# Queries and keys projected ahead of V at the change of batch, with GpSimd mixing the first tiles between its query chunks

## The diff under test

TensorE first makes queries and keys of all four chunks, then V of all four. For that all four chunks of x are loaded ahead, the last two into the memory of `pr` (which holds the routing logits at the end of the batch before, so these loads wait for the matmuls that read them). VectorE and ScalarE do V after all keys. GpSimd rotates one chunk, mixes tiles 0 and 1, then rotates a chunk and mixes one tile twice, then rotates the fourth chunk and mixes tiles 4 to 6. The key tables move to the half of `AX` that tiles 4 to 7 use, as tiles 0 to 3 are now written while keys are still rotated. The waits for V move from before the first scores to before the first turn.

```diff
-        axf = AX[:, :, :, :, :].rearrange("p t q s n -> p (t q s n)").bitcast(F32)
+        axf = AX[:, TG // 2:TG, :, :, :].rearrange("p t q s n -> p (t q s n)").bitcast(F32)
-        xT_s = [phf[:, i * KT * CW:(i + 1) * KT * CW].rearrange("p (k n) -> p k n", k=KT) for i in range(2)]
+        prf = pr[:, :, :].rearrange("p a n -> p (a n)")
+        xT_s = [f[:, i * KT * CW:(i + 1) * KT * CW].rearrange("p (k n) -> p k n", k=KT) for f in (phf, prf) for i in range(2)]
...
# SyncE
             tables()
-            for c in range(2):
+            for c in range(NC):
                 keys_load(0, c)
             barrier(sp, 1)
             for b in range(B):
-                sp.wait_ge(s_k, b * (2 * NC) + 4)
-                keys_load(b, 2)
-                sp.wait_ge(s_v, b * (2 * NC) + 4)
-                keys_load(b, 3)
...
                 if b + 1 < B:
-                    for c in range(2):
+                    for c in range(NC):
+                        if c == 2:
+                            sp.wait_ge(s_mp, b * MP + MP_SLOTS)
                         keys_load(b + 1, c)
...
# GpSimd
-                for c in range(NC):
+                def queries(c):
+
                     n = slice(c * CW, (c + 1) * CW)
...
-                for t in range(LEAD):
+                def first_tile(t):
                     mixq(0, t, True)
                     mixq_high(0, t)
                     mixq_low(0, t)
+
+                queries(0)
+                g.wait_ge(s_rq, b * (6 * NC) + 6)
+                apart(g)
+                for t in range(2):
+                    first_tile(t)
+                queries(1)
+                first_tile(2)
+                queries(2)
+                first_tile(3)
+                queries(3)
+                g.wait_ge(s_rq, b * (6 * NC) + 6 * NC)
+                g.wait_ge(s_kp, (b + 1) * (4 * NC))
+                apart(g)
+                for t in range(TG // 2, LEAD):
+                    first_tile(t)
...
# ScalarE
+                    for k, kr in enumerate((kr0, kr1)):
+                        a.wait_ge(s_rk, b * (4 * NC) + 4 * c + 1 + k)
+                        a.activation(KH[:, c % 2 * KT + k, c // 2, :], kr, ACT.Copy,
+                                     scale=KSCALE).then_inc(s_kh, 1)
+                for c in range(NC):
                     if c == 0:
                         a.wait_ge(s_out, b * 64 + 1)
                     for h in range(2):
                         n_v = b * (2 * NC) + 2 * c + h
                         a.wait_ge(s_vc, n_v + 1)
                         a.activation(V[:, JC * c + 2 * h:JC * c + 2 * h + 2, :, 0, :], vb[h], ACT.Copy).then_inc(s_vh, 1)
-                    for k, kr in enumerate((kr0, kr1)):
...
+                    if first and t == 2:
+                        a.wait_ge(s_rq, (b + 1) * (6 * NC))
+                        a.wait_ge(s_rk, (b + 1) * (4 * NC))
+                        a.wait_ge(s_vl, (b + 1) * (2 * NC))
...
# VectorE
-                    for work in ((v_bias, rope), (rope, v_bias))[part]:
-                        work()
+                    rope()
                     for k, kr in enumerate((kr0, kr1)):
                         v.wait_ge(s_kh, b * (2 * NC) + 2 * c + k + 1)
                         v.scalar_tensor_tensor(out=KL[:, part * KT + k, pair, :], in0=kr, scalar=KSCALE,
                                                in1=KH[:, part * KT + k, pair, :],
                                                op0=ALU.mult, op1=ALU.subtract).then_inc(s_rk, 1)
+                for c in range(NC):
+                    for h in range(2):
+                        n_v = b * (2 * NC) + 2 * c + h
+                        v.wait_ge(s_v, n_v + 1)
+                        if c >= 1:
+                            v.wait_ge(s_vl, n_v - 1)
+                        v.tensor_tensor(vb[h].rearrange("p j g d -> p j (g d)"),
+                                        psP[:, h, :].rearrange("p (j d) -> p j d", j=2),
+                                        bv_s[:, :].unsqueeze(1).broadcast_to([P, 2, DIM]),
+                                        ALU.add).then_inc(s_vc, 1)
                     for h in range(2):
...
# TensorE
                 for c in range(NC):
-                    for work in ((queries, values, keys), (keys, queries, values))[c % 2]:
-                        work(c)
+                    queries(c)
+                    keys(c)
+                for c in range(NC):
+                    values(c)
                 pe.wait_ge(s_raw, (b + 1) * (2 * NC))
-                pe.wait_ge(s_vl, (b + 1) * (2 * NC))
                 pe.wait_ge(s_rk, (b + 1) * (4 * NC))
                 apart(pe)
...
-                    if not fresh:
+                    if fresh:
+                        pe.wait_ge(s_vl, (b + 1) * (2 * NC))
+                    else:
                         pe.wait_ge(s_ml, T * NC + 2 * hf + 1)
```

More of the change, by code:

```diff
@@ L227, in seq_layer @@
         s_w = sem("s_w")
-        s_xT = [sem("s_xT0"), sem("s_xT1")]
+        s_xT = [sem(f"s_xT{c}") for c in range(NC)]
         s_k = sem("s_k")
@@ L349, in keys_load @@
             def keys_load(b, c):
-                sp.dma_start(xT_s[c % 2], xT[b][:, :, c * CW:(c + 1) * CW]).then_inc(s_xT[c % 2], 16)
+                sp.dma_start(xT_s[c], xT[b][:, :, c * CW:(c + 1) * CW]).then_inc(s_xT[c], 16)
             tables()
-            for c in range(2):
+            for c in range(NC):
                 keys_load(0, c)
@@ L473, in _ @@
                     g.tensor_tensor(Q[:, 1, n], tc, td, ALU.add).then_inc(s_rq, 1)
-                g.wait_ge(s_rq, b * (6 * NC) + 6 * NC)
-                g.wait_ge(s_kp, (b + 1) * (4 * NC))
-                apart(g)
                 def mixq(it, t, fresh):
@@ L672, in _ @@
                         a.activation(V[:, JC * c + 2 * h:JC * c + 2 * h + 2, :, 0, :], vb[h], ACT.Copy).then_inc(s_vh, 1)
-                    for k, kr in enumerate((kr0, kr1)):
-                        a.wait_ge(s_rk, b * (4 * NC) + 4 * c + 1 + k)
-                        a.activation(KH[:, c % 2 * KT + k, c // 2, :], kr, ACT.Copy,
-                                     scale=KSCALE).then_inc(s_kh, 1)
                 def exps(T, t, h, early):
@@ L1202, in keys @@
                     for half in range(2):
-                        pe.wait_ge(s_xT[half], b * (8 * NC) + 16 * (c // 2) + 16)
+                        pe.wait_ge(s_xT[c // 2 * 2 + half], b * 16 + 16)
                     for f in range(2):
@@ L1210, in keys @@
                                 mm = pe.matmul(psS[half * HP:(half + 1) * HP, 2 + f, :], wqk_s[:, k, w0:w0 + HP],
-                                               xT_s[half][:, k, :], start=k == 0, stop=k == KT - 1,
+                                               xT_s[c // 2 * 2 + half][:, k, :], start=k == 0, stop=k == KT - 1,
                                                tile_position=(0, half * HP))
@@ L1215, in queries @@
                 def queries(c):
-                    xc = xT_s[c % 2]
-                    pe.wait_ge(s_xT[c % 2], b * (8 * NC) + 16 * (c // 2) + 16)
+                    xc = xT_s[c]
+                    pe.wait_ge(s_xT[c], b * 16 + 16)
                     for f in range(2):
```

## The program it belongs to

```python
# x (4, 2048, 256), 16 heads of 16
qkv = x @ Wqkv.T + bqkv
q, k, v = jnp.split(qkv, 3, axis=-1)          # each to (b, heads, n, 16)
q = apply_rope(q); k = apply_rope(k)
logits = jnp.einsum('bhid,bhjd->bhij', q, k) * SCALE
logits = jnp.einsum('bhij,gh->bgij', logits, Wpre)
attn = jax.nn.softmax(logits, axis=-1)
attn = jnp.einsum('bhij,gh->bgij', attn, Wpost)
out = jnp.einsum('bhij,bhjd->bhid', attn, v)
...
x = _layernorm(x + out @ Wout.T + bout)
x = _layernorm(x + ffn(x))
```

## The kernel as it stood

| | before |
|---|---|
| median of 3 runs | 8314.1 us (8303.17 to 8323.11) |
| the profiled execution's own time | 8313.78 us |
| its span | 8311.6 us |
| TensorE busy | 7998.6 us (96%) |
| VectorE busy | 7562.7 us (91%) |
| ScalarE busy | 6886.2 us (83%) |
| GpSimd busy | 6144.5 us (74%) |
| the last change of batch: first projection to first score | 6233.16 to 6291.02 us |
| stretch 6270 to 6290 us, TensorE busy | 8.49 of 20 us, granted clock 0.77 |
| stretch 6310 to 6330 us, TensorE busy | 20.00 of 20 us, granted clock 1.00 |
| stretch 70 to 90 us (first batch), TensorE busy | 7.48 of 20 us, granted clock 0.66 |

### Profiler output for the unedited kernel

The page is one execution under the profiler, slowest core; times in us unless marked ns, Lnnn a source line. Parts: engine busy times, 40 slices in busy tenths (PEclk is TensorE's granted clock), DMA queues, the critical chain, the costliest instruction groups (busy, mean ns, idle before and its releaser), DMA issues.

```text
span 8311.6 us, 450171 instructions
## 1 busy us (share of the span) xinstructions
PE 7998.6 (96%) x182764; PEld 4651.1 (56%) x182764; DVE 7562.7 (91%) x13142; ACT 6886.2 (83%) x11772; POOL 6144.5 (74%) x12130
## 2 busy tenths in 40 slices
PE   7999999998899999999889999999989999999997
PEld 4555555555555555555545555555555555555554
DVE  7999999997899999999789999999978999999996
ACT  5888888886688898888568888888956988888884
POOL 6777778774677777777477777777747778777873
PEclk9999999998999999999899999999989999999998
DMA  1011111113101111111210111111121011111112
GB/s 53 24 28 26 27 26 28 26 27 91 34 25 26 28 26 26 28 27 26 90 35 25 26 28 26 27 27 27 26 89 36 25 26 28 26 28 26 27 26 92
DMA packets 265760, 284.09 MB, mean 34 GB/s; under 512 B 41088, under 2 KB 252672, under 8 KB 261376
## 3 DMA queue, kind: packets, MB, share of 16 engines
q1 hardware_dynamic: 263680, 255.07, 11.3%
HBM read 78.75 MB, written 39.85 MB: 14 GB/s over the span
## 4 chain that ended last, share of the span: by engine, by line
PE 81%; DVE 8%; issue 7%; POOL 2%; ACT 1%; DVEq 1%; POOLq 0%; DMA 0%; SPq 0%; ACTq 0%
PE psS L1262 53%; PE psP L1281 16%; PE psO L1296 6%; DVE big L900 3%; DVE pl L928 2%; PE psM L1307 2%; DVE spare L889 1%; PE psS L1392 1%; PE psS L1421 1%; PE psM L1322 1%; ACT big L707 1%; PE psS L1223 0%; PE psS L1210 0%; POOL at L488 0%; PE psM L1315 0%
## 5 line engine op out<-in xcount | busy, mean ns | idle before, releaser
L1262 PE MATMUL psS<-KH,AX 64*128 64x512 f16 x32768 | 3929.1, 377 | 52.1 <-DMA AX<-AX 50.1
L707 ACT ACTIVATE big<-psP 128x512 f16<-128x512 f32 x4096 | 2224.6, 596 | 832.0 <-PE psP L1281 829.0
L900 DVE SCALAR_TENSOR_TENSOR big<-psP,big 128x512 f16<-128x512 f32 x4096 | 2615.0, 680 | 182.5 <-ACT big L707 181.8
L688 ACT ACTIVATE pr<-psS,nb 128x1024 f32<-128x1024 f32 x2048 | 2293.5, 1120 | 99.0 <-DVE nb L889 87.3
L1262 PEld LDWEIGHTS psS<-KH,AX 64*128 64x128 f16 x32768 | 1450.2, 94 | 1516.1 <-DMA AX<-AX 51.7
L724 ACT ACTIVATE ph<-pr 128x1024 f16<-128x1024 f32 x2048 | 2169.5, 1059 | 32.4
L928 DVE TENSOR_TENSOR pl<-pr,ph 128x1024 f16<-128x1024 f32 (+1 forms) x2048 | 2121.0, 1036 | 0.0
L1262 PE MATMUL psS<-KL,AX 64*128 64x512 f16 x16384 | 2106.4, 376 | 0.0
L1281 PE MATMUL psP<-rh,ph 64*128 64x64 f16 x32768 | 1671.2, 191 | 87.4 <-DVE big L900 63.0
L1281 PEld LDWEIGHTS psP<-rh,ph 64*128 64x128 f16 x32768 | 1469.9, 95 | 498.8 <-DVE big L900 324.2
L1281 PE MATMUL psP<-rh,pl 64*128 64x64 f16 x32768 | 1668.2, 190 | 4.3 <-issue 3.9
(11 more groups left out here) (139 smaller groups left out, 6494.4 us busy)
## 6 DMA issues: line engine op xcount, KB each, us to landing
AX<-AX SPq DMA_DIRECT2D x2048, 64.0 KB, 2.0
ph<-in_xT SPq DMA_DIRECT2D x16, 512.0 KB, 8.8
xr<-in_x SPq DMA_DIRECT2D x64, 128.0 KB, 2.3
Q<-in_w SPq DMA_DIRECT2D x8, 1024.0 KB, 7.1
out<-V SPq DMA_DIRECT2D x16, 512.0 KB, 3.9
d_x<-x SPq DMA_DIRECT2D x60, 128.0 KB, 2.1
d_xn<-xn SPq DMA_DIRECT2D x60, 128.0 KB, 2.4
d_lg<-lg SPq DMA_DIRECT2D x60, 128.0 KB, 2.0
```

Source lines behind the costliest of these rows:

```text
L688: a.activation(pr[:, p, h * N2:(h + 1) * N2], psS[:, 2 * h:2 * h + 2, :].rearrange("p c n -> p (c n)"), ACT.Exp, bias=nb[:, p, h:h + 1], s ...
L707: a.activation(PT[:, hf * JH:(hf + 1) * JH, :, 0, i0:i0 + HQ], psP[:, ih, :].rearrange("p (j g i) -> p j g i", j=JH, g=H), ACT.Copy, scale ...
L900: v.scalar_tensor_tensor(out=PT[:, js, :, 1, i0:i0 + HQ], in0=psP[:, ih, :].rearrange("p (j g i) -> p j g i", j=JH, g=H), scalar=MDROP, in ...
L1262: mm = pe.matmul(psS[:, 2 * hp + half, :], AX[rows, k8, kq, s_, :], K_[rows, kq, hp, :], start=n == 0, stop=n == len(steps) - 1, tile_posi ...
```

## Timing with the edit

Change in run time: -0.3%.

The changed kernel took 8287.21 us (median of 8 runs, 8282.6 to 8306.97) against 8316.63 us before (8 runs, 8303.17 to 8323.57): a ratio of 0.997 with a 95% interval of 0.9961 to 0.998, so 29.4 us or 0.35% faster by the medians. The profiled execution took 8282.6 us, with a span of 8280.4 us, 31.2 us less than before.

The account below looks back on a forecast made before the run. TensorE was taken as the bound almost everywhere except at the change of batch, where it waits for GpSimd. About 10.3 us a batch, 41 us in four, less a few for VectorE and GpSimd slowing each other, gave 8278 us, between 8262 and 8300.

Parts of the forecast that it names:

- GpSimd's line sets the first turn, and closing its pauses brings the turn forward.: At a change of batch, GpSimd's idling delays TensorE; without its two pauses the turn could start near 6299.5, not 6309.89.
- The line ends 6.39 + 4.01 = 10.4 us earlier.: GpSimd's query chunks, seven tiles and first weights end 10.4 us earlier once queries and keys come first.
- VectorE ends where it ended.: VectorE's end at the change of batch stays at 6286.8, as before, putting the last V matmul near 6284.
- TensorE then needs 15.6 us from the first score to the turn.: At the change of batch, TensorE needs 18.87 - 3.28 = 15.6 us from first score to turn, arriving near 6299.6.
- TensorE pauses some 5 us before V's second chunk, until VectorE is through with the keys.: In the projections at the change of batch, TensorE waits some 5 us for VectorE's keys, then runs V at its own pace.
- The gain stays.: After the turn TensorE is full again in both kernels, so about 10.3 us a batch is kept, 41 us in four.
- The strongest way to the other side: Key phase stretched 15 us by slowed VectorE, scores near 6299, turn 4.7 us later per batch: 8333 us; chance of slower 0.04.

## Looking back

### Why the prediction was right, and where its sizes were off

The kernel became 0.35% faster, 8316.63 to 8287.21 us, where I forecast 8278 us and a range of 8262 to 8300. A change of batch is counted here from TensorE's first projection to the first turn, its first multiplication by the post-mixing weights; the figures are of the last of the four unless said otherwise. **The main cause:** at each of the four changes of batch GpSimd used to idle for raw queries (6.39 and 4.01 us at the last of them), and its line of work, from the first rotated query to the first low weights (`rl`, the low half of the first tile's post-mixing weights), is what TensorE's first turn waits for. With these pauses closed, the stretch from TensorE's first projection to its first turn fell from 76.73 to 69.95 us at the last change of batch, and by 27.9 us over all four.

- *GpSimd's line sets the first turn, and closing its pauses brings the turn forward.* Right. TensorE waited 3.28 us for GpSimd's low weights before and 1.70 us after. With one tile fewer in that line (six ahead instead of seven) the turn came 1.72 us earlier, though the first score did not.
- *The line ends 6.39 + 4.01 = 10.4 us earlier.* This is the term that was mis-sized. It took the work between the pauses as fixed. Without its pauses the line was 70.46 - 10.40 = 60.06 us of work before and 63.86 us after (6215.19 to 6279.05): 3.8 us were lost again to slower instructions (the subtraction for a mixed tile alone went from 6.0 to 8.0 us), and the stretch gained 6.8 us, not 10.3. I had named that slowing, but took off only some 5 us for all four batches (8314.1 - 41 gives 8273, and I said 8278); it was 3.8 us at this one alone, and the four gained 27.9 us, 13 less than the 41 I had started from. With VectorE's low parts of V taken out (ScalarE wrote a second copy of V in their place) GpSimd's unchanged instructions took 60.84 us. So its line does depend on what VectorE does beside it. That these eight subtractions alone cost the 3.8 us isn't shown, as VectorE did them before the change too, at another time.
- *VectorE ends where it ended.* Also too short: it finished V at 6266.69, 57.5 us after the first projection, against 53.7 us before (6286.81 - 6233.16); V's low parts alone went from 7.5 to 10.8 us. The first score came 54.2 us after the first projection where I had worked out 50.8 (last V matmul near 6284, so 6284 - 6233.16).
- *TensorE then needs 15.6 us from the first score to the turn.* It needed 15.75 - 1.70 = 14.05 us. Before, it had waited 12.53 us for the first tile and began its scores at 3.60 us for 16 matmuls (granted clock 0.90 over the stretch up to the turn); after, it came straight from V and ran them in 1.90 us each time (granted clock 1.00, the upper of its two levels). So two errors of mine, a first score 3.4 us later and a way to the turn 1.6 us shorter, cancelled in part, which was luck: TensorE was ready 68.2 us after the first projection, where I had said 66.4. Neither set the turn, since GpSimd arrived last, after 69.9 us.
- *TensorE pauses some 5 us before V's second chunk, until VectorE is through with the keys.* Right, 6.37 us.
- *The gain stays.* Right: from each first turn to the next batch's first projection both kernels take the same, 1988 to 1992 us.

The strongest way to the other side was that VectorE, slowed by GpSimd, would stretch the key phase by 15 us and bring the turn 4.7 us later than before. It did not come: VectorE ended 3.9 us later, and the turn came 6.8 us earlier.

What I did not say, and the runs showed: the two halves of the change close the same two pauses. The new order of projections alone, with no tile mixed early, took 8290.81 us and 70.10 us from first projection to first turn; mixing between the query chunks alone, in the old order, took 8293.92 us and 72.51 us. Their gains of 6.6 and 4.2 us don't add up: both together gain 6.8 us. Over all four changes of batch it is 24.9 and 17.9 us, and 27.9 together. After the new order the early tiles are finished long before anybody reads them, as the first score is held by V and the first turn by the sum of GpSimd's work, which the interleaving doesn't shorten (63.10 us without it, 63.86 with it). With the new order alone GpSimd was even ready 0.98 us before TensorE, which came late because it had waited 10.16 us, and not 6.37, for VectorE's keys: the two arrive so close together that what slows one of them decides which sets the turn. Mixing between the chunks alone gained less because V, whose place and wait were the old ones, held the first score until 56.3 us after the first projection; whether the old order or the old wait did this isn't shown.

Which instructions got longer speaks for one cause of the slowing. VectorE's additions that read PSUM kept their 680 ns, and its subtractions of two SBUF operands went from 976 to 1393 ns, when GpSimd no longer paused. GpSimd's subtraction for a mixed tile took 668 ns on average before the change, 886 ns after it, and 705 ns when VectorE's V subtractions were taken out of the changed kernel. The Trainium skill, page "SBUF — State Buffer", section "SBUF: two separate sides", says that VectorE and GpSimd share one port pair as an exclusive lock, which a VectorE operation with two SBUF inputs needs as well when the GpSimd operation reads SBUF, and that whoever comes second blocks for the whole instruction. The traces agree in which instructions get longer; the lock itself they don't show.

### What to carry to other kernels

A pause closed on one of two engines that slow each other is worth less than its length: work out from the trace how long the same instructions take with the other engine active, and charge the whole line at that rate (here 3.8 us of 10.4 us were lost again). When an engine works through a fixed queue up to the point where the bound engine waits for it, reordering inside the queue gains only the pauses that it closes; beyond that, the total of the queue counts. A cheap test of who sets that point is to take one item out of the queue: here one tile fewer brought the turn 1.72 us forward, about TensorE's wait of 1.70 us, and then TensorE was last. And before two changes are added up, look whether they close the same gap.

### What the runs showed of the hardware

I had not expected single instructions to get so much longer. VectorE's subtraction (L875) and addition (L876) of 128x512 float32 in SBUF have one shape, and in the changed kernel they appear with these durations, one of 0.69 us and one of 1.75 us, with a multiplication of GpSimd beside them:

```profile
6243.25 0.69 DVE L875 TENSOR_TENSOR big<-big 128x512 f32<-128x512 f32 x1
6243.35 1.72 POOL L466 TENSOR_TENSOR big<-big 128x512 f32<-128x512 f32 x1
6243.86 1.75 DVE L876 TENSOR_TENSOR big<-big 128x512 f32<-128x512 f32 x1
```

The same addition in the kernel before, at a time when GpSimd was idle:

```profile
6247.69 0.68 DVE L858 TENSOR_TENSOR big<-big 128x512 f32<-128x512 f32 x1
```

GpSimd's multiplication is recorded from 6243.35 to 6245.07, where the same shape takes 1.27 us elsewhere, and VectorE's addition, recorded from 6243.86, ends half a microsecond after it. Read in order, GpSimd's is recorded long because it began behind VectorE's first, and VectorE's second because it had to wait for GpSimd's end. That reading of the order is an inference from the starts and ends; that both stretch is what the rows show. With the new order of projections alone, where GpSimd rotated queries almost without a break, VectorE's additions of this kind all stretched, to 7.0 us for what takes some 2.7 us alone (4 times 0.68):

```profile
L868 DVE TENSOR_TENSOR big<-big 128x512 f32<-128x512 f32 x4 | 7.0, 1753 | 0.0
```
